# The rotary stage of a transformer block: slots for products and outputs, one x buffer, output weights in halves

**Profile.** How to read it: one execution, slowest core, us unless ns; L and a number is a source line. 1 busy time by engine, 2 the same in 40 slices (tenths; PEclk the granted TensorE clock), 3 DMA queues, 4 the chain that set the end, 5 groups by cost and what they waited for, 6 DMA issues and landing times. The chain is left out here.

```text
span 3481.1 us, 52516 instructions
## 1 busy us (share of the span) xinstructions
PE 2957.8 (85%) x17660; PEld 2497.5 (72%) x17660; DVE 2433.8 (70%) x4570; ACT 1891.3 (54%) x3930; POOL 1391.4 (40%) x1295
## 2 busy tenths in 40 slices
PE   7999968888888799994787676589999999996786
PEld 6889856666666589884677655467777777775776
DVE  6433467777777663347899756478888888887986
ACT  4444446666667444442333332278888888872332
POOL 3200422222221140023344356556676666663443
PEclk9999989999999899997899887789999999998898
DMA  5557300000000114641100245532222222201001
GB/s 171 194 190 273 117 19 1 1 0 0 0 0 0 58 55 174 243 155 49 51 0 0 55 175 192 207 106 72 67 73 68 70 68 73 68 22 51 0 0 49
DMA packets 120378, 275.50 MB, mean 79 GB/s; under 512 B 20086, under 2 KB 55926, under 8 KB 113270
## 3 DMA queue, kind: packets, MB, share of 16 engines
q1 hardware_dynamic: 108662, 177.74, 15.6%
q0 software_dynamic: 11520, 95.24, 7.4%
HBM read 182.35 MB, written 90.58 MB: 78 GB/s over the span
## 5 line engine op out<-in xcount | busy, mean ns | idle before, releaser
L143 PE MATMUL psum<-rounded 128*128 128x512 f32 (+3 forms) x1856 | 681.8, 367 | 80.3 <-DVE plain L1754 31.0
L144 PE MATMUL psum<-rounded 128*128 128x512 f32 (+3 forms) x1856 | 658.1, 355 | 0.0
L145 PE MATMUL psum<-rounded 128*128 128x512 f32 (+3 forms) x1856 | 656.3, 354 | 0.0
L1922 POOL TENSOR_TENSOR plain<-plain 128x512 f32<-128x512 f32 x512 | 517.2, 1042 | 248.7 <-DVE plain L1975 248.7
L143 PEld LDWEIGHTS psum<-rounded 128*128 128x128 f32 (+1 forms) x1856 | 375.9, 203 | 121.3 <-issue 40.0
L557 DVE TENSOR_TENSOR rounded<-plain,rounded 128x512 fp32r<-128x512 f32 x272 | 187.8, 691 | 381.4 <-ACT rounded L374 375.3
L1965 DVE TENSOR_REDUCE plain<-psum 128x1 f32<-128x512 f32 x512 | 351.7, 687 | 134.0 <-PE psum L2016 121.6
L1938 ACT ACTIVATE plain<-psum,plain 128x512 f32<-128x512 f32 x512 | 354.5, 692 | 164.7 <-DVE plain L1965 164.4
L145 PEld LDWEIGHTS psum<-rounded 128*128 128x128 f32 (+1 forms) x1856 | 372.7, 201 | 35.2
L144 PEld LDWEIGHTS psum<-rounded 128*128 128x128 f32 (+1 forms) x1856 | 375.5, 202 | 24.3
L1969 DVE TENSOR_TENSOR rounded<-psum,rounded 128x512 fp32r<-128x512 f32 x512 | 347.8, 679 | 6.3 <-ACT rounded L1944 5.7
(11 more groups left out here) (196 smaller groups left out, 6513.5 us busy)
## 6 DMA issues: line engine op xcount, KB each, us to landing
qk_d<-rounded SPq DMA_DIRECT2D x40, 1024.0 KB, 4.2
rounded<-qk_d SPq DMA_DIRECT2D x512, 64.0 KB, 2.0
rounded<-qk_d SPq DMA_DIRECT2D x128, 128.0 KB, 2.6
y_sorted<-plain SPq DMA_DIRECT2D x19, 512.0 KB, 3.9
plain<-x_sorted SPq DMA_DIRECT2D x18, 512.0 KB, 11.4
v_d<-rounded SPq DMA_DIRECT2D x8, 1024.0 KB, 3.9
rounded<-v_d SPq DMA_DIRECT2D x32, 256.0 KB, 3.3
plain<-in_L_ffn_w_dram SPq DMA_DIRECT2D x4, 1024.0 KB, 6.7
```

Of the source, the lines that this page charges most:

```text
L143: nc.tensor.matmul(out_, w_hi, v_hi, start=start, stop=False)
L144: nc.tensor.matmul(out_, w_hi, v_lo, start=False, stop=False)
L145: return nc.tensor.matmul(out_, w_lo, v_hi, start=False, stop=stop)
L1922: nc.gpsimd.tensor_tensor(pr, pr, A.r_sum[:, at:at + 1].to_broadcast([P, SEQ]), ALU.mult).then_inc(S["norm"], 1)
```

**Starting point.**

| What | Value |
|---|---|
| Time, median of 3 | 3486.26 us |
| Profiled execution, its own time | 3483.53 us |
| Its span | 3481.1 us |
| First and last start of the turn (L1752), 40 in all | 1990.6 and 2245.6 us |
| Busy in the whole span: PE, DVE, ACT, POOL | 85%, 70%, 54%, 40% |

**Task.**

```python
def _L1_attn_ref(x, Wq, Wk, Wv, Wo):
    q = (x @ Wq).reshape(B, L, H, DH)
    k = (x @ Wk).reshape(B, L, KV, DH)
    v = (x @ Wv).reshape(B, L, KV, DH)
    ...
    q = q * cos + _rotate_half(q) * sin
    k = k * cos + _rotate_half(k) * sin
    ...
    return out @ Wo
...
x = x + _L1_attn_ref(_layernorm(x, axis=-1), L1_attn_Wq, L1_attn_Wk, L1_attn_Wv, L1_attn_Wo)
```

**Change tried.** Products (`by_cos`, `by_sin`) get three slots, and the turn of group n waits for the low part of group n-3 in place of n-2. The outputs get four slots with a semaphore each. The normalised x has one buffer in place of two. The next batch's x is transposed after group 3 and split after turn 4, each one group later. The output weights pass through a buffer of half the size, in two loads; the halves are split after groups 7 and 17 in place of all after group 7.

```diff
-            out = R.take(2, 4, SEQ)
+            out = R.take(4, 4, SEQ)
-            xn = F.take(2, TT, D)
+            xn = F.take(TT, D)
-            by_cos, by_sin = F.take(2, 2, SEQ), F.take(2, 2, SEQ)
-            raw_o = F.take(H1, D)
+            by_cos, by_sin = F.take(3, 2, SEQ), F.take(3, 2, SEQ)
+            raw_o = F.take(H1 // 2, D)
...
+        WO_STEPS = (7, 17)
...
+            load_wo(0)
             for n in range(NG):
                 b, c = divmod(n, NGRP1)
+                if n == WO_STEPS[0] + 2:
+                    sp.wait_ge(S["wo2"], 2)
+                    load_wo(1)
                 sp.wait_ge(S["lo"], n + 1)
-                sp.dma_start(qk_d[b, c].rearrange("a r t -> r a t"), A.out[:, n % 2].bitcast(F32)
-                             ).then_inc(S[f"st{n % 2}"], 16)
+                sp.dma_start(qk_d[b, c].rearrange("a r t -> r a t"), A.out[:, n % 4].bitcast(F32)
+                             ).then_inc(S[f"st{n % 4}"], 16)
...
             def normalise(b):
                 act.wait_ge(S["ln_shift"], b + 1)
-                act.wait_ge(S["xT_ps"], max(b - 1, 0))
+                act.wait_ge(S["xT_ps"], b)
...
             def hi(n):
-                at = n % 2
-                act.wait_ge(S[f"st{at}"], 16 * (n // 2))
+                at, slot = n % 3, n % 4
+                act.wait_ge(S[f"st{slot}"], 16 * (n // 4))
...
-                if c == 3 and b + 1 < NBATCH:
+                if c == 4 and b + 1 < NBATCH:
                     xT_hi(b + 1)
...
-                if n == 7:
-                    act.wait_ge(S["raw_o"], 2 * 16)
-                    nc.scalar.activation(A.wo1, A.raw_o, ACT.Copy).then_inc(S["wo1"], 1)
-                    nc.scalar.activation(A.wo2[0:D1], A.raw_o[0:D1], ACT.Copy).then_inc(S["wo2"], 1)
+                if n in WO_STEPS:
+                    part = WO_STEPS.index(n)
+                    heads = slice(part * H1 // 2, (part + 1) * H1 // 2)
+                    act.wait_ge(S["raw_o"], 2 * 16 * (part + 1))
+                    nc.scalar.activation(A.wo1[:, heads], A.raw_o, ACT.Copy).then_inc(S["wo1"], 1)
+                    nc.scalar.activation(A.wo2[0:D1, heads], A.raw_o[0:D1], ACT.Copy).then_inc(S["wo2"], 1)
...
             def turn(n):
-                at = n % 2
+                at, ps = n % 3, n % 2
                 dve.wait_ge(S["ab_ps"], n + 1)
-                dve.wait_ge(S["lo"], max(n - 1, 0))
+                dve.wait_ge(S["lo"], max(n - 2, 0))
...
-                    if c == 3:
+                    if c == 4:
                         xT_lo(b + 1)
...
                     group(NGRP1 * b + c)
-                    if c == 2 and b + 1 < NBATCH:
+                    if c == 3 and b + 1 < NBATCH:
                         transpose_x(b + 1)
```

More of the change, by code:

```diff
@@ L1598, in macaron @@
             SEMS = ("raw scaled raw_o tables w_hi w_lo wo1 wo2 " + LN_SEMS + " ln_shift xT_ps xT_hi xT_lo ab_ps by_cos by_sin"
-                    " sum summed hi lo v_ps v_hi v_lo st0 st1 vst0 vst1")
+                    " sum summed hi lo v_ps v_hi v_lo st0 st1 st2 st3 vst0 vst1")
         NGRP1 = 1 + H1 // 4
@@ L1630, in qkv1_sync, with load_wo @@
             sp.dma_start(A.sin, tables[3]).then_inc(S["tables"], 16)
-            for half in range(2):
-                sp.dma_start(A.raw_o[D1 * half:D1 * (half + 1)],
-                             wo.rearrange("(h p) n -> p h n", p=D1)).then_inc(S["raw_o"], 16)
+            def load_wo(part):
+                heads = wo.rearrange("(h p) n -> p h n", p=D1)[:, part * H1 // 2:(part + 1) * H1 // 2]
+                for half in range(2):
+                    sp.dma_start(A.raw_o[D1 * half:D1 * (half + 1)], heads).then_inc(S["raw_o"], 16)
+            load_wo(0)
             for n in range(NG):
                 b, c = divmod(n, NGRP1)
+                if n == WO_STEPS[0] + 2:
+                    sp.wait_ge(S["wo2"], 2)
+                    load_wo(1)
                 sp.wait_ge(S["lo"], n + 1)
-                sp.dma_start(qk_d[b, c].rearrange("a r t -> r a t"), A.out[:, n % 2].bitcast(F32)
-                             ).then_inc(S[f"st{n % 2}"], 16)
+                sp.dma_start(qk_d[b, c].rearrange("a r t -> r a t"), A.out[:, n % 4].bitcast(F32)
+                             ).then_inc(S[f"st{n % 4}"], 16)
                 if c == NGRP1 - 1:
@@ L1642, in qkv1_sync @@
                                  ).then_inc(S[f"vst{b % 2}"], 16)
+            for i in range(4):
+                sp.wait_ge(S[f"st{i}"], 16 * NG // 4)
             for i in range(2):
-                sp.wait_ge(S[f"st{i}"], 16 * NG // 2)
                 sp.wait_ge(S[f"vst{i}"], 16 * NBATCH // 2)
@@ L1650, in qkv1_gpsimd @@
             for n in range(NG + 1):
-                at = n % 2
+                at = n % 3
                 if n % NGRP1 == 1 and n // NGRP1 + 1 < NBATCH:
@@ L1660, in qkv1_gpsimd @@
                 if n:
-                    at = (n - 1) % 2
+                    at, slot = (n - 1) % 3, (n - 1) % 4
                     pool.wait_ge(S["hi"], n)
-                    nc.gpsimd.tensor_tensor(A.out[:, at, 2:4], A.by_cos[:, at], A.out[:, at, 0:2].bitcast(F32),
+                    nc.gpsimd.tensor_tensor(A.out[:, slot, 2:4], A.by_cos[:, at], A.out[:, slot, 0:2].bitcast(F32),
                                             ALU.subtract).then_inc(S["lo"], 1)
@@ L1671, in normalise @@
                 act.wait_ge(S["ln_shift"], b + 1)
-                act.wait_ge(S["xT_ps"], max(b - 1, 0))
+                act.wait_ge(S["xT_ps"], b)
                 for t in range(TT):
-                    last = nc.scalar.activation(A.xn[:, b % 2, t, :], x[:, b * TT + t, :], ACT.Identity,
+                    last = nc.scalar.activation(A.xn[:, t, :], x[:, b * TT + t, :], ACT.Identity,
                                                 bias=ln_shift[:, t:t + 1], scale=ln_rstd[:, t:t + 1])
@@ L1684, in hi @@
             def hi(n):
-                at = n % 2
-                act.wait_ge(S[f"st{at}"], 16 * (n // 2))
+                at, slot = n % 3, n % 4
+                act.wait_ge(S[f"st{slot}"], 16 * (n // 4))
                 act.wait_ge(S["summed" if on_vector(n) else "sum"], sums_before(n))
-                nc.scalar.activation(A.out[:, at, 0:2], A.by_cos[:, at], ACT.Copy).then_inc(S["hi"], 1)
+                nc.scalar.activation(A.out[:, slot, 0:2], A.by_cos[:, at], ACT.Copy).then_inc(S["hi"], 1)
             def v_hi(b):
@@ L1747, in turn @@
             def turn(n):
-                at = n % 2
+                at, ps = n % 3, n % 2
                 dve.wait_ge(S["ab_ps"], n + 1)
-                dve.wait_ge(S["lo"], max(n - 1, 0))
+                dve.wait_ge(S["lo"], max(n - 2, 0))
                 cos, sin = (w.unsqueeze(1).to_broadcast([P, 2, SEQ]) for w in (A.cos, A.sin))
-                nc.vector.tensor_tensor(A.by_cos[:, at], A.ab_ps[:, at], cos, ALU.mult).then_inc(S["by_cos"], 1)
+                nc.vector.tensor_tensor(A.by_cos[:, at], A.ab_ps[:, ps], cos, ALU.mult).then_inc(S["by_cos"], 1)
                 if not on_vector(n):
-                    nc.vector.tensor_tensor(A.by_sin[:, at], A.ab_ps[:, at], sin, ALU.mult).then_inc(S["by_sin"], 1)
+                    nc.vector.tensor_tensor(A.by_sin[:, at], A.ab_ps[:, ps], sin, ALU.mult).then_inc(S["by_sin"], 1)
                     return
                 dve.wait_ge(S["by_cos"], n + 1)
-                nc.vector.tensor_tensor(A.ab_ps[:, at], A.ab_ps[:, at], sin, ALU.mult).then_inc(S["by_sin"], 1)
+                nc.vector.tensor_tensor(A.ab_ps[:, ps], A.ab_ps[:, ps], sin, ALU.mult).then_inc(S["by_sin"], 1)
                 dve.wait_ge(S["by_sin"], n + 1)
-                nc.vector.tensor_tensor(A.by_cos[:, at, 0], A.by_cos[:, at, 0], A.ab_ps[:, at, 1], ALU.subtract
+                nc.vector.tensor_tensor(A.by_cos[:, at, 0], A.by_cos[:, at, 0], A.ab_ps[:, ps, 1], ALU.subtract
                                         ).then_inc(S["summed"], 1)
-                nc.vector.tensor_tensor(A.by_cos[:, at, 1], A.by_cos[:, at, 1], A.ab_ps[:, at, 0], ALU.add
+                nc.vector.tensor_tensor(A.by_cos[:, at, 1], A.by_cos[:, at, 1], A.ab_ps[:, ps, 0], ALU.add
                                         ).then_inc(S["summed"], 1)
@@ L1790, in qkv1_vector @@
                         shift(b + 1)
-                    if c == 3:
+                    if c == 4:
                         xT_lo(b + 1)
-                if n == 8:
-                    dve.wait_ge(S["wo1"], 1)
-                    nc.vector.tensor_tensor(A.wo2[D1:], A.raw_o[D1:], A.wo1[D1:].bitcast(F32),
+                if n - 1 in WO_STEPS:
+                    part = WO_STEPS.index(n - 1)
+                    heads = slice(part * H1 // 2, (part + 1) * H1 // 2)
+                    dve.wait_ge(S["wo1"], part + 1)
+                    nc.vector.tensor_tensor(A.wo2[D1:, heads], A.raw_o[D1:], A.wo1[D1:, heads].bitcast(F32),
                                             ALU.subtract).then_inc(S["wo2"], 1)
@@ L1807, in transpose_x @@
```

(2 more changed lines are left out.)

**Outcome.** The edit saved 1.7% of the run time.

The kernel with the change takes 3429.21 us (median of four runs, 3424.82 to 3430.78), the kernel before 3487.42 us in the same comparison; the ratio is 0.9832, 95% interval 0.9815 to 0.9849. That is 58.2 us less. The forty turns (now L1763) start between 1992.9 and 2190.7 us, 197.8 us apart where they were 255.0, so 57.2 of the 58.2 us left between the first and the last turn. A batch of five groups now takes 197.8 / 39 x 5 = 25.4 us.

What follows compares the result with a forecast made beforehand. Waiting for slots was taken as the bound; VectorE's 19.5 us, 2.5 to 5 and 1 to 4 made 23 to 28.5 us a batch, 26.5 taken. Saving 6.2 us in eight batches, about 48, gave 3438 us, range 3420 to 3466.

Steps and rivals of the forecast that it cites:

- 26.5 us a batch: Time forecast for five groups in the stage rotating q and k, taken from 23 to 28.5 us; 32.7 us before.
- The turn's wait for the subtraction and the rounding's wait for stores should go: In the stage rotating q and k, most of VectorE's 64.1 us goes with three product slots; four output slots remove ScalarE's 7.20 us wait.
- The store wait comes from the order on the sync queue: Stores of groups 0 and 1 are held until the previous batch's v is ready; rounding of group 2 waits 7.20 us.
- Turning x a group later is a cost that comes back: Next batch's group 0 waits for x's low part behind turn 4; VectorE idles 5.0 us at lower clock, half at upper.
- One to four us a batch while group 4 stands behind the transposes: Time added to each batch, 1 to 4 us, while group 4's multiplication stands behind the transposes of the next x.
- VectorE's own 19.5 us a batch: VectorE's work per batch of five groups, from 19.47 us busy in a 32 us stretch of the kernel before.
- The clock: Strongest opposing case: clock stays low, groups, transposes and late x run at 0.42 us per matmul; about 33 us a batch, 3490 us.
- The strongest other way: Clock stays low, every matmul of groups, transposes and late x takes 0.42 us; a batch about 33 us, total about 3490 us.
- The halved output weights are worth nearly nothing: Loading and splitting the output weights in halves moves the same work in smaller pieces, worth nearly nothing.

**Why the prediction was right in the time and direction, and where a step missed.**

The prediction said 3438 us, range 3420 to 3466, and faster; 3429.21 us was measured. The sum was built on 26.5 us a batch, where 25.4 was measured, and saved 6.2 us in each of eight batches, which is 49.6 us and not the 48 that it went on with. That it came so near is in part luck: VectorE's work in a batch was taken 2.1 us too low, and an idle time that did not come stood against it. The main cause of the 58 us is that VectorE's turns, its products of a group with cos and sin, no longer wait for slots, neither for product slots nor behind roundings that wait for output slots. With two slots of each kind and the rest of the change the kernel took 3493.57 us, with three product slots 3470.48, with four output slots 3472.55, with both 3429.21. Each kind is worth 21 to 23 us alone and both together 64.4, since either kind that is short holds up the chain: with two product slots the turn waits 55.4 us for the subtraction that frees its slot; with two output slots the rounding waits 88.5 us for stores, and the split of the next x, which stands behind it on ScalarE, makes VectorE wait 29.0 us.

- *The turn's wait for the subtraction and the rounding's wait for stores should go.* Shown: in the whole stage 64.1 us fell to 1.6 and 69.1 us to nothing.
- *The store wait comes from the order on the sync queue, where the v store holds back the stores of groups 0 and 1.* True of the wait that it was read from, but not the whole cause. In one batch of the kernel before, group 0's subtraction ended at 2100.46 us and its store left only at 2105.01, behind the v store, and the rounding of group 2 waited 7.20 us for it; group 1's subtraction ended only at 2108.35, so its store was not held. With three product slots, two output slots and the v store moved behind those two stores, 8.0 us of the 41.3 us that two output slots in place of four had cost came back, and rounding still waited 71.0 us in all: in one batch 5.53 us for group 1's store, which nothing held and which took 4.3 us to land, and 3.20 us for group 2's, which now lay behind the v store and took 7.2 us. So with two slots the store's own landing time is a cause beside the order, and how the two share the 69.1 us that rounding waited in the kernel before stays open. The forecast did not depend on it: with four output slots no rounding waits for a store.
- *Turning x a group later is a cost that comes back.* This is the step that failed. The idle time it named is there, about in the size it gave (5.0 us at the lower clock, half that at the upper): VectorE stands 5.64 us before turn 0 (the turn of group 0) in one batch, at a granted clock of 0.50, and 3.19 us in the next, at 1.00; and with two slots of each kind late x (x turned a group later) and the rest of the change cost 6.4 us (3493.57 us against 3487.15). But it was counted as a cost alone. With the slots of the change, turning x early again made the kernel 19.6 us slower (3448.79 us): TensorE then waited 59.4 us for the normalised x, against 2.1 us (43.9 in the kernel before), with group 3 behind the transposes. VectorE's idle time before turn 0 fell from 28.6 to 5.4 us in all, as the prediction would have it, but 33.2 us came up before turn 3. Of the 58.2 us, 19.6 hang on the late turning; without the new slots it came with a loss.
- *One to four us a batch while group 4 stands behind the transposes.* Mis-sized: x is normalised while group 3 is multiplied, so that in one batch of the kernel after TensorE stood 1.04 us before the transposes, and VectorE 0.20 us before turn 4.
- *VectorE's own 19.5 us a batch.* It is 107.82 us in five batches, 21.6 us. The 2.1 more is one small instruction, ln_shift, 1.85 us longer at the median (below), and the second half of the output weights, 2.29 us once in five batches; together they come to slightly more than the difference. So a batch is 21.6 us of work and 3.8 us of idle time, 25.4 us, where 19.5 + 2.5 to 5 + 1 to 4 was summed up and 26.5 us taken; the missing idle time before turn 4 outweighs the longer instruction.
- *The clock.* The strongest other way, all matmuls at 0.42 us, did not come: the granted clock is 0.92 in five batches after, against 0.81 in about four before, with TensorE busy 97.29 of 127 us against 87.06 of 128. Group 0 ran at the lower of the two levels (1.2 GHz, granted 0.50) in one batch, after TensorE had been idle 4.01 us, and at the upper (2.4 GHz, granted 1.00) in the next, after 2.19 us.
- *The halved output weights are worth nearly nothing.* Not tested by itself, and neither is the one x buffer: every kernel here with late x or new slots has both.

Where the late x gains can be followed on VectorE: between the first and the last turn it stands 50.3 us with early x against 34.8, 8.5 us more before turns and 7.0 us more before ln_shift, where it waits for GpSimd's ln_rstd; and it is busy 166.4 us against 163.0. Together that is the 18.9 us by which the turns lie further apart (216.7 us against 197.8). Open stays how the 64.4 us would split with early x, as the slots were varied only beside late x.

**What to carry to other kernels.**

Where a chain of engines passes a value through several small rings of buffers, count how many steps each ring must cover; here deepening both rings gave 64.4 us and the two alone 44.1 us in sum, so one deepened ring that disappoints is no verdict on the other. A step moved later is not only a cost: ask what stands behind it on an in-order engine where it is now (group 3 behind the transposes) as well as where it goes (group 0 behind the low part of x). A wait for a store can come from the order on the queue and from the store's own landing time at once: moving the store that stood in front gave back 8.0 of 41.3 us here, and put it in front of another.

**What the runs showed of the hardware that was not expected.**

A tiny VectorE instruction waits out a GpSimd instruction. ln_shift, on 128 x 4 elements, took 155 ns in the kernel before and 2.0 us after (columns: duration ns min/median/max, first and last start, form):

```profile
L1738 DVE SCALAR_TENSOR_TENSOR ln_shift<-ln_mv,ln_rstd x8: 155/155/164, 1975.0 to 2199.1; 128x4 f32<-128x4 f32 x8
```

```profile
L1749 DVE SCALAR_TENSOR_TENSOR ln_shift<-ln_mv,ln_rstd x8: 154/2006/2025, 1976.9 to 2158.3; 128x4 f32<-128x4 f32 x8
```

In the kernel before, one GpSimd subtraction ended at 2100.46 us and ln_shift started at 2100.99. In the kernel after, one ln_shift starts at 2108.80 us, during a subtraction, and the two end at 2110.82 and 2110.80; all six long ones end like this, within 0.02 us. The subtraction:

```profile
2108.42 2.38 POOL L1672 TENSOR_TENSOR rounded<-plain,rounded 128x1024 fp32r<-128x1024 f32 x1
```

The products of a turn run beside such a subtraction at their usual 1.21 us (one at 2105.08 us beside a subtraction from 2105.10); they read one operand from PSUM, ln_shift reads both from SBUF. It also goes the other way: where VectorE splits the second half of the output weights, with both operands in SBUF, the subtraction that starts meanwhile takes 4.01 us in place of 2.4 (and 4.02 us in the kernel with the v store moved):

```profile
2088.65 2.29 DVE L1808 TENSOR_TENSOR rounded<-plain,rounded 64x2048 fp32r<-64x2048 f32 x1
```

```profile
2089.14 4.01 POOL L1672 TENSOR_TENSOR rounded<-plain,rounded 128x1024 fp32r<-128x1024 f32 x1 [0.43 <-ACT rounded L1697]
```

The Trainium skill, page "SBUF — State Buffer", section "Who interferes with whom", describes a pair of SBUF ports that VectorE and GpSimd share under an exclusive lock; the 2.02 us beside GpSimd against 0.155 us alone agree with it. No run here takes the overlap away in the kernel after, but the kernel with four output and two product slots, where turns wait for GpSimd, has it back at 154 ns: one starts there at 2101.12 us, after a subtraction that ended at 2100.59.
